# A mixture-of-experts block with the middle tile made transposed at once and the weights copied to a ring

## What was changed

The first product is made with the weights as the stationary operand and the transposed tokens as the moving one, in four pieces of 128 middle units. So the middle tile comes out with its units on the partitions; the first bias is then one number per partition, and ScalarE adds it in the SiLU itself, in four pieces. Weights and biases of an expert lie together in one row of 1156 elements (W1, W2, four columns of b1, b2), and VectorE copies the row of each block's expert to one of four fixed places, two blocks ahead. TensorE and ScalarE read those, need no expert number, and TensorE's program is written out for all 72 blocks instead of looped. The preparation transposes b1 with the scales instead of broadcasting it.

```diff
-        hb, hid, hT, y_blk = sb("hb", [P, 2, FH]), sb("hid", [P, 2, FH]), sb("hT", [P, 2, HC, P]), sb("y_blk", [P, 4, D])
+        w_ring = sb("w_ring", [P, RING, EW])
+        hT, y_blk = sb("hT", [P, 2, HC, P]), sb("y_blk", [P, 4, D])
...
+        def pe_x(pe, b):
+            if 0 <= b < BLOCKS:
+                pe.wait_ge(loaded[b % 4], b // 4 * 16 + 16)
+                below(pe, x_ready, b - 1)
+                nc.tensor.transpose(x_ps[:, b % 2, 0:P], x_blk[:, b % 4], t.ident[:]).then_inc(xT_done, 1)
+
+        def pe_hidden(pe, b):
+            if 0 <= b < BLOCKS:
+                pe.wait_ge(x_ready, b + 1)
+                pe.wait_ge(w_ready, b + 1)
+                below(pe, hT_ready, b - 1)
+                for c in range(HC):
+                    last = nc.tensor.matmul(h_ps[:, b % 2, c * P:c * P + P], w_ring[:, b % RING, c * P:c * P + P], xT[:, b % 2], start=True, stop=True)
+                last.then_inc(h_done, 1)
+
+        def pe_out(pe, b):
+            if 0 <= b < BLOCKS:
+                pe.wait_ge(hT_ready, b + 1)
+                below(pe, y_ready, b - 1)
+                for c in range(HC):
+                    last = nc.tensor.matmul(y_ps[:, b % 2, 0:D], hT[:, b % 2, c], w_ring[:, b % RING, W2_AT + c * D:W2_AT + c * D + D],
+                                            start=c == 0, stop=c == HC - 1)
+                last.then_inc(y_done, 1)
+
...
+        def act_x(act, b):
+            if 0 <= b < BLOCKS:
+                act.wait_ge(xT_done, b + 1)
+                below(act, h_done, b - 1)
+                nc.scalar.activation(xT[:, b % 2], x_ps[:, b % 2, 0:P], ACT.Copy).then_inc(x_ready, 1)
+
+        def act_hidden(act, b):
+            if 0 <= b < BLOCKS:
+                act.wait_ge(h_done, b + 1)
+                below(act, y_done, b - 1)
+                for c in range(HC):
+                    last = nc.scalar.activation(hT[:, b % 2, c], h_ps[:, b % 2, c * P:c * P + P], ACT.Silu,
+                                                bias=w_ring[:, b % RING, B1_AT + c:B1_AT + c + 1])
+                last.then_inc(hT_ready, 1)
+
...
         def dve_step(dve, it, k):
             b = it * 4 + k
-            if ok(it, k + 1):
-                ...
-                nc.vector.tensor_tensor(hb[:, s], h_ps[:, s], t.b1[:, bass.ds(dve_expert[k + 1] * FH, FH)], ALU.add).then_inc(h_biased, 1)
+            if ok(it, k + 2):
+                expert = expert_of(dve, it, k + 2)
             if ok(it, k - 1):
                 dve.wait_ge(y_done, b)
...
-                nc.vector.tensor_tensor(y_blk[:, (k - 1) % 4], y_ps[:, 0:D], t.b2[:, bass.ds(dve_expert[k - 1] * D, D)], ALU.add).then_inc(y_ready, 1)
+                nc.vector.tensor_tensor(y_blk[:, (k - 1) % 4], y_ps[:, (k - 1) % 2, 0:D], w_ring[:, (k - 1) % RING, B2_AT:B2_AT + D], ALU.add)\
+                    .then_inc(y_ready, 1)
+            if ok(it, k + 2):
+                below(dve, y_ready, b - 1)
+                nc.vector.tensor_copy(w_ring[:, (k + 2) % RING], t.w12[:, bass.ds(expert * EW, EW)]).then_inc(w_ready, 1)
...
             def _(pe):
-                program(pe, pe_step)
+                for b in range(-2, BLOCKS):
+                    pe_x(pe, b + 2)
+                    pe_hidden(pe, b + 1)
+                    pe_out(pe, b)
...
             def _(act):
                 for b in range(-2, BLOCKS):
-                    act_step(act, b)
+                    act_hidden(act, b)
+                    act_x(act, b + 2)
...
-            t.w1, t.w2 = sbr("w1", [P, E * FH]), sbr("w2", [P, E * FH])
-            t.b1, t.b2 = sbr("b1", [P, E * FH]), sbr("b2", [P, E * D])
+            t.w12 = sbr("w12", [P, E * EW])
```

More of the change, by code:

```diff
@@ L34 @@
 BLOCKS += -BLOCKS % 4
-LOW_ROW = 32
+W2_AT, B1_AT = FH, 2 * FH
+B2_AT = B1_AT + HC
+EW = B2_AT + D
 Q4 = P // 4
@@ L81, in prepare @@
         gate_b = sb("gate_b", [P, E])
-        rows, cols = sb("rows", [P, P]), sb("cols", [P, NORMS])
+        rows, cols = sb("rows", [P, P]), sb("cols", [P, NORMS + R_G2])
         w1_in, w2_in, w_sq = sb("w1_in", [P, E, HC, P]), sb("w2_in", [P, E, FH]), sb("w_sq", [P, FH])
@@ L133, in _ @@
                 sp.dma_start(rows[R_G2:NORMS, :], a["w2_g"]).then_inc(once, 16)
+                sp.dma_start(rows[NORMS:NORMS + R_G2, :], a["b1"].rearrange("e (c p) -> (e c) p", p=P)).then_inc(once, 16)
                 w1_v = a["w1_v"].rearrange("e (c p) d -> e p c d", p=P)
@@ L153, in _ @@
                 sp.dma_start(t.out_bias[:, 0:1], a["bo"].rearrange("(p o) -> p o", o=1)).then_inc(broadcast, 16)
-                sp.dma_start(t.b1[:], a["b1"].rearrange("(o e) n -> o (e n)", o=1).broadcast_to([P, E * FH])).then_inc(broadcast, 16)
-                sp.dma_start(t.b2[:], a["b2"].rearrange("(o e) n -> o (e n)", o=1).broadcast_to([P, E * D])).then_inc(broadcast, 16)
+                sp.dma_start(t.w12_by_e[:, :, B2_AT:EW], a["b2"].rearrange("(o e) n -> o e n", o=1).broadcast_to([P, E, D])).then_inc(broadcast, 16)
                 sp.wait_ge(stored, CHUNKS * 16)
                 sp.wait_ge(a_loaded, 4 * 16)
-                sp.wait_ge(broadcast, 4 * 16)
+                sp.wait_ge(broadcast, 3 * 16)
             @block.tensor
@@ L180, in _ @@
                 transposes(0)
-                pe.wait_ge(once, 2 * 16)
+                pe.wait_ge(once, 3 * 16)
                 nc.tensor.transpose(i_ps[:, 0:P], rows[:], t.ident[:]).then_inc(rowsT, 1)
@@ L244, in _ @@
                 act.wait_ge(rowsT, 1)
-                nc.scalar.activation(cols[:], i_ps[:, 0:NORMS], ACT.Copy).then_inc(cols_ready, 1)
+                nc.scalar.activation(cols[:], i_ps[:, 0:NORMS + R_G2], ACT.Copy).then_inc(cols_ready, 1)
                 root(2)
@@ L263, in _ @@
                             act.wait_ge(wT_done, i + 1)
-                            dst = (t.w1, t.w2)[i % 2]
-                            nc.scalar.activation(dst[:, i // 2 * FH:i // 2 * FH + FH], xw_ps[:, i % 4], ACT.Copy).then_inc(w_kept, 1)
+                            nc.scalar.activation(t.w12_by_e[:, i // 2, i % 2 * FH:i % 2 * FH + FH], xw_ps[:, i % 4], ACT.Copy).then_inc(w_kept, 1)
                 for i in (2 * E - 2, 2 * E - 1):
                     act.wait_ge(wT_done, i + 1)
-                    dst = (t.w1, t.w2)[i % 2]
-                    nc.scalar.activation(dst[:, i // 2 * FH:i // 2 * FH + FH], xw_ps[:, i % 4], ACT.Copy).then_inc(w_kept, 1)
+                    nc.scalar.activation(t.w12_by_e[:, i // 2, i % 2 * FH:i % 2 * FH + FH], xw_ps[:, i % 4], ACT.Copy).then_inc(w_kept, 1)
                 act.wait_ge(made, 6)
@@ L358, in _ @@
                 step(nc.vector.reciprocal(nrm[:], nrm[:]))
-                nc.vector.tensor_tensor(wscale[:], cols[:], nrm[:], ALU.mult).then_inc(scale_ready, 1)
+                nc.vector.tensor_tensor(wscale[:], cols[:, 0:NORMS], nrm[:], ALU.mult).then_inc(scale_ready, 1)
                 dve.wait_ge(counted, 1)
@@ L434, in _ @@
                 pool.wait_ge(scale_ready, 1)
+                pool.wait_ge(cols_ready, 1)
+                nc.gpsimd.tensor_copy(t.w12_by_e[:, :, B1_AT:B2_AT], cols[:, NORMS:NORMS + R_G2].rearrange("p (e c) -> p e c", c=HC))
                 for e in range(E):
@@ L447, in experts @@
 def experts(nc, t):
+    RING = 4
     with ExitStack() as ctx:
@@ L460, in experts @@
         x_blk, xT = sb("x_blk", [P, 4, D]), sb("xT", [P, 2, P])
-        hb, hid, hT, y_blk = sb("hb", [P, 2, FH]), sb("hid", [P, 2, FH]), sb("hT", [P, 2, HC, P]), sb("y_blk", [P, 4, D])
-        x_ps, h_ps, t_ps = psum("x_ps", [P, 2, 512]), psum("h_ps", [P, 2, FH]), psum("t_ps", [P, 2, FH])
-        y_ps, a_ps = psum("y_ps", [P, 512]), psum("a_ps", [P, 4, P])
+        w_ring = sb("w_ring", [P, RING, EW])
+        hT, y_blk = sb("hT", [P, 2, HC, P]), sb("y_blk", [P, 4, D])
+        x_ps, h_ps, y_ps, a_ps = psum("x_ps", [P, 2, 512]), psum("h_ps", [P, 2, FH]), psum("y_ps", [P, 2, 512]), psum("a_ps", [P, 4, P])
         loaded, stored = [sem(f"loaded{k}") for k in range(4)], [sem("stored0"), sem("stored1")]
-        xT_done, x_ready, h_done, h_biased, h_ready = (sem(n) for n in ("xT_done", "x_ready", "h_done", "h_biased", "h_ready"))
-        hT_done, hT_ready, y_done, y_ready = (sem(n) for n in ("hT_done", "hT_ready", "y_done", "y_ready"))
+        xT_done, x_ready, h_done, hT_ready, y_done, y_ready = (
+            sem(n) for n in ("xT_done", "x_ready", "h_done", "hT_ready", "y_done", "y_ready"))
+        w_ready = sem("w_ready")
         aT_done, a_kept, cast, bias_chain = (sem(n) for n in ("aT_done", "a_kept", "cast", "bias_chain"))
@@ new lines, in pe_attention_weights @@
+        def pe_attention_weights(pe, j):
+            below(pe, a_kept, j)
+            for i in range(4):
+                last = nc.tensor.transpose(a_ps[:, i], t.aw_in[:, i, j], t.ident[:])
+            last.then_inc(aT_done, 1)
+        def act_x(act, b):
[11 more added lines that the diff above has]
+                last.then_inc(hT_ready, 1)
@@ L487, in pe_step, with act_attention_weights, dve_step @@
+        def act_attention_weights(act, j):
```

(34 more changed lines are left out.)

## The program it belongs to

```python
gates = softmax(xf @ gw.T + gate_b)
_, top_idx = top_k(gates, 2)
for i in range(8):
    mask = any(top_idx == i, axis=1)[:, None]
    h = (xf * mask) @ W1[i].T + b1[i]        # W1: weight-normalised, 512 x 128
    h = h * sigmoid(h)
    out = out + mask * (h @ W2[i].T + b2[i])  # W2: 128 x 512
```

## The kernel as it stood

| | |
|---|---|
| median of 3 runs | 1181.98 us (1181.75 to 1182.13) |
| profiled execution, span | 1182.57 us, 1180.8 us |
| mean granted TensorE clock | 0.968 |
| busy TensorE, VectorE, ScalarE, GpSimd | 91%, 56%, 54%, 66% |
| 130 to 180 us: busy TensorE, VectorE, ScalarE, GpSimd | 47.80, 17.98, 24.82, 27.32 us |
| 130 to 180 us: granted clock | 1.00 |
| ScalarE, one copy of 128x128 from PSUM (line 531) | 273 ns |
| TensorE, one transpose of x (line 492) | 286 ns |
| VectorE, one addition of the second bias (line 562) | 291 ns |

### One profiled run, no edit

The page is one execution under the profiler, slowest core; times in us unless marked ns, Lnnn a source line. Parts: engine busy times, 40 slices in busy tenths (PEclk is TensorE's granted clock), DMA queues, the critical chain, the costliest instruction groups (busy, mean ns, idle before and its releaser), DMA issues.

```text
span 1180.8 us, 19071 instructions
## 1 busy us (share of the span) xinstructions
PE 1079.6 (91%) x6203; PEld 624.9 (53%) x6204; DVE 664.9 (56%) x862; ACT 636.0 (54%) x1004; POOL 782.0 (66%) x541
## 2 busy tenths in 40 slices
PE   5637999999799999999999999999999999999971
PEld 4525666666455555555555555555555555555520
DVE  6592333333356666566766665666666566666631
ACT  3725445544455555655665565566556556655631
POOL 0263555641177777788777778877777878787782
PEclk9968999999899999999999999999999999999985
DMA  7801121112101110011011100100110011012001
GB/s 215 250 2 35 47 51 47 51 47 39 30 5 26 34 30 23 23 26 41 23 30 36 42 23 23 43 23 24 35 48 23 24 41 26 23 30 55 23 23 36
DMA packets 56156, 49.42 MB, mean 42 GB/s; under 512 B 11104, under 2 KB 44176, under 8 KB 55952
## 3 DMA queue, kind: packets, MB, share of 16 engines
q1 hardware_dynamic: 51728, 39.52, 12.5%
q0 software_dynamic: 4352, 8.92, 3.1%
HBM read 22.72 MB, written 8.91 MB: 27 GB/s over the span
## 4 chain that ended last, share of the span: by engine, by line
PE 70%; issue 2%; POOL 2%; DVE 1%; ACT 0%; POOLq 0%; DVEq 0%
PE o_ps L744 20%; PE st_ps L723 15%; PE m_ps L733 7%; PE st_ps L727 5%; PE st_ps L803 4%; PE st_ps L810 3%; PE g_ps L781 3%; PE st_ps L703 2%; PE st_ps L711 1%; PE st_ps L713 1%; PE st_ps L704 1%; PE st_ps L705 1%; PE st_ps L712 1%; PE g_ps L703 1%; PE g_ps L704 1%
## 5 line engine op out<-in xcount | busy, mean ns | idle before, releaser
L875 DVE TENSOR_REDUCE nmax<-m_ps 128x2 f32<-128x1024 f32 x256 | 311.1, 1215 | 97.6 <-PE m_ps L733 96.9
L935 POOL TENSOR_TENSOR e_sum<-e_sum,e_sb 128x1024 f32<-128x1024 f32 x128 | 304.5, 2379 | 23.6 <-ACT e_sb L820 13.8
L820 ACT ACTIVATE e_sb<-st_ps 128x1024 f32<-128x1024 f32 x256 | 248.8, 1022 | 131.3 <-PE st_ps L727 131.3
L744 PE MATMUL o_ps<-e_sb,v_sb 128*64 128x512 f32 x1024 | 247.7, 605 | 0.0
L935 POOL TENSOR_TENSOR e_sum<-e_sb 128x1024 f32<-128x1024 f32 x64 | 153.0, 2391 | 48.9 <-ACT e_sb L820 48.0
L949 POOL TENSOR_TENSOR o_sb<-o_sb,r_rows 128x512 f32<-128x512 f32 x64 | 80.7, 1282 | 128.9 <-DMA r_rows<-r_inv 128.9
L881 DVE RECIPROCAL r_inv<-g_ps 128x256 f32<-128x256 f32 x64 | 111.9, 1750 | 55.0 <-PE g_ps L781 55.0
L568 POOL DMA_INDIRECT exp_x_blk<-xn_rows,slot_token x72 | 69.4, 963 | 92.5 <-PE exp_x_ps L492 85.8
L744 PEld LDWEIGHTS o_ps<-e_sb,v_sb 128*64 128x64 f32 x1024 | 62.2, 136 | 113.7 <-issue 74.4
L886 DVE SCALAR_TENSOR_TENSOR q_lo<-st_ps,bias_all,q_hi 128x512 fp32r<-128x512 f32 x64 | 48.0, 750 | 130.3 <-ACT q_hi L851 130.3
L733 PE MATMUL m_ps<-k_hi,q_hi 64*128 64x512 f32 x512 | 115.6, 448 | 3.7 <-DVE nmax L875 2.6
(11 more groups left out here) (198 smaller groups left out, 1683.7 us busy)
## 6 DMA issues: line engine op xcount, KB each, us to landing
r_rows<-r_inv SPq DMA_DIRECT2D x256, 64.0 KB
y_rows<-exp_y_blk SPq DMA_DIRECT2D x36, 128.0 KB, 1.8
pre_w_in<-in_w_v SPq DMA_DIRECT2D x16, 256.0 KB, 5.7
pre_xn<-in_x SPq DMA_DIRECT2D x4, 512.0 KB, 5.8
xn_rows<-pre_xn SPq DMA_DIRECT2D x4, 512.0 KB, 7.4
b<-in_b SPq DMA_DIRECT2D x1, 2048.0 KB, 10.5
x_in<-in_x SPq DMA_DIRECT2D x8, 256.0 KB, 3.3
out<-out_sb SPq DMA_DIRECT2D x8, 256.0 KB, 2.7
```

The lines of the kernel that those rows point to most:

```text
L744: last = nc.tensor.matmul(o_ps[rows], v_sb[:, p // 4 % 3, kc, c0:c0 + HD], e_sb[:, i % 4, head], start=kc == 0, stop=kc == 3)
L820: nc.scalar.activation(e_sb[:, i % 4], st_ps[:, s % 2 * 2:s % 2 * 2 + 2], ACT.Exp).then_inc(exp_done, 1)
L875: nc.vector.tensor_reduce(nmax[:, p % 2, qt, 0:P:HD], m_ps[:], axis=AX.X, op=ALU.max, negate=True).then_inc(max_done, 1)
L935: nc.gpsimd.tensor_tensor(e_sum[:, p % 4], first, e_sb[:, i % 4], ALU.add).then_inc(e_added, 1)
```

## Expected

TensorE was taken to set the pace of the experts' stage. A block falling from 2.72 to 2.2 us over 71 blocks saves 37 us, the rest staying as it is: 1146 us, range 1134 to 1162.

## On the chip

Change in run time: -3.5%.

The changed kernel takes 1139.86 us (median of 4 runs, 1139.66 to 1140.72) against 1182.04 before: a ratio of 0.9645, 95% interval 0.9628 to 0.9662. The profiled execution's span fell from 1180.8 to 1138.2 us. Nearly all of these 42.6 us lie in the experts' stage: the attention's first matmul started at 296.89 us before and starts at 254.90 now (42.0 us earlier), and what follows takes 883.3 us where it took 883.9. The first transpose of x starts at 89.42 us against 89.31.

What follows compares the result with a forecast made beforehand.

Steps and rivals of the forecast that it cites:

- the very 2.2 us that was taken: Experts' stage, TensorE: time per block after the change, chosen between 2.12 and 2.39 us, against 2.72 before.
- take the four transposes off, 0.60 us, from 2.72: Experts' stage, TensorE: removing the middle tile's four transposes takes 0.60 us off a block of 2.72, giving 2.12.
- two loads on TensorE: Experts' stage: the change removes two loads of an expert's number on TensorE; no time was set for them.
- the floor that was set at 2.12 us: Experts' stage, TensorE: lower bound for a block after the change, 2.72 us less 0.60 for the transposes.
- VectorE's copy is hidden, though narrowly: Experts' stage: VectorE's copy of 1156 elements, at most 1.4 us, finishes within about one block's time before TensorE wants it.
- ScalarE's five pieces need 1.4 us and fit: Experts' stage: ScalarE's five 128x128 pieces per block, 0.27 us each, need 1.4 us and fit within a block.
- The feared case: Experts' stage: copy waits for GpSimd, VectorE sets the pace at 3.0 us a block, kernel about 1200 us; slower given 0.05.

Runs made afterwards that it cites:

- the ring alone: Changed kernel with ring, fixed addresses and written-out TensorE program kept, but the middle tile made the old way with four transposes, first bias left out: 1155.43 us, ratio 0.9771.

## Review

### Why the prediction came out right, and which of its steps did not

The forecast was 1146 us within 1134 to 1162, faster; the kernel takes 1139.9. The direction, the stage and the saving per block were right; that a block came out at the very 2.2 us that was taken was luck, for the terms behind it were wrong in opposite directions.

**Main cause.** TensorE sets the pace of the experts' stage, and a block fell from 2.72 us to 2.20 on average. Two parts did it. The larger is that TensorE no longer loads the expert's number: with the ring and its fixed addresses, but the middle tile still made in the old form and transposed, the kernel takes 1155.4 us, 26.5 less than before. The loads are the reason, for the kernel before with its loop kept and one load ahead of it in place of six per four blocks takes 1155.6 us, and an undisturbed block the same 2.30. The smaller part is the transposed form: from 1155.4 to 1139.9 us, 15.6.

**The step "take the four transposes off, 0.60 us, from 2.72".** The size was wrong on both sides. The transposes hold TensorE for 0.44 us (from the first one's start to the next matmul's), since neighbouring matmuls overlap; 0.60 is the duration of the group from the first one's start to the last one's end. And the gaps after register loads were named in the forecast but given no price. A group of four blocks took 10.75 us before, 2.69 a block, and 2.30 a block without the loads: 0.39 us a block, nearly as much as the transposes. (The forecast counted two loads on TensorE; the program has six in four blocks.) So the floor that was set at 2.12 us was too high; where nothing else disturbs it, a block takes 1.90.

**The step "VectorE's copy is hidden, though narrowly".** TensorE hardly waits for it: twice, 1.8 us in all. The copy was priced at up to 1.4 us from an operation with two sources; it takes 0.80 on average, 0.75 at the least. Its price is paid elsewhere: GpSimd's gathers went from 963 to 1135 ns and its casts of 512 columns from 627 to 1024. Within the changed kernel, casts of 128 columns took 0.30 us with no copy beside them and 0.72 with one. In the stretch with the casts of 512 columns, GpSimd needs 5.0 us for two blocks, in which TensorE needs 3.8, and TensorE waits about 1 us per pair for a gather. With the copy made as an addition of a zero column from PSUM, 1350 ns long, GpSimd's durations are back at 964 and 623 and the kernel takes 1130.8 us. So the copy's hold on GpSimd costs 9.1 us.

The Trainium skill says of this, in "SBUF — State Buffer", section "SBUF: two separate sides", that a pair of SBUF ports is shared by VectorE and GpSimd, that a VectorE operation in a two-port mode holds it for its whole length if it starts first, and that GpSimd's writing of DMA descriptors then waits; the casts of 0.30 us that took 0.72 beside a copy, and the gathers' growth from 963 to 1135 ns, agree. "VectorE: DVE Perf Modes" of the Trainium skill, section "The perf-mode tier table", gives a float32 copy within SBUF twice the rate of an addition that reads PSUM; 750 against 1350 ns, a factor of 1.8, agrees roughly.

**The step "ScalarE's five pieces need 1.4 us and fit".** The price was right: 1.14 us for the four pieces of the middle tile and 0.29 for the tokens' copy. They do not fit in the first eight blocks. There ScalarE makes a block's middle tile only after it has copied a set of the attention's weights, for which it waits until TensorE has transposed them behind the previous block's output; TensorE then waits 0.77 us for the middle tile, and a block takes 3.37 us. With the ring alone, where ScalarE's steps stand in another order, such blocks took 2.74 us with no wait of TensorE. A run of the changed kernel with that order alone was not made.

**How the sum held.** Undisturbed, a block became 0.30 us shorter than the 2.2 that was taken, which makes 71 x (2.20 - 1.90) = 21 us over the stage. Two stretches that the forecast gave no price took as much back: the first eight blocks, 8 x (3.37 - 1.90) = 12 us, and the stretch where the copy holds GpSimd up, 9 us by the run with the addition from PSUM. So the average came to 2.20 us, the figure taken, and 71 x (2.72 - 2.20) = 37 us. Another 4.5 us come from the start: the first output begins at 95.09 us, not 99.54. With the ring alone, where a block still passes TensorE in four steps, it begins at 97.18; so the step that fell away can account for 2.1 us of the 4.5 at most. Ahead of the first output TensorE transposed two sets of the attention's weights before, with a wait of 1.29 us for ScalarE between them, one set with the ring alone, and none now; the shares were not measured by themselves.

**The feared case, VectorE waiting for GpSimd and setting the pace at 3.0 us a block,** did not come: single copies took up to 1.29 us in the cast stretch, and VectorE still waited for TensorE 87.6 us in all between 95 and 250 us. In the changed kernel the contention fell mostly on the other engine. It can fall on VectorE: in the kernel with the ring alone seven copies that began just after GpSimd had begun a subtraction took 1.76 to 1.87 us.

**What stays open.** Put back into the changed kernel behind the eight hidden matmuls, one load a block cost nothing that can be measured (1141.2 against 1139.9 us). In the old program, written out, the loads still cost about 12 us (1167.3 against 1155.6), and in its loop 27. Their number does not set the price by itself: in the loop, two of a group's four blocks have one load each, at the same place of the program, and took 2.81 and 2.30 us; the two with two loads took 2.91 and 2.73. Whether it is their place, the address computed from the loop's counter, or how much work is queued ahead of them was not separated.

### What to carry to other kernels

Price a group of matmuls by the distance from its start to the next one's, not by its duration, and give every gap of the pacing engine a price as well as every instruction. An engine's register load can cost as much as real work in one program (0.39 us a block here) and nothing measurable in another, so it has to be tried; what decides it was not shown here. Where a second engine prepares something for the pacing one, look at what stands ahead of it in that engine's order. A new copy on an engine with time to spare is not free until one has looked at what it does to the engine next to it: here the slower copy gave the faster kernel.

### What the runs showed of the hardware that was not expected

- A copy of 1156 float32 columns within SBUF took 0.75 us undisturbed, and GpSimd's gathers grew by 172 ns on average beside it (963 to 1135); a 1.35 us operation that reads one input from PSUM left them at 964.
- A float32 copy of 1156 columns that VectorE began just after GpSimd had begun a subtraction of 512 columns took 1.76 to 1.87 us instead of 0.75 (kernel with the ring alone, seven copies), and the subtraction kept its 1.27 us.
- A loop's edge on TensorE cost nothing (2.30 us for every block) when the program within it had no register loads, and about 15 us in all (1182.6 to 1167.3) when it had; writing the program out also gave the loads fixed addresses.
